# Expert routing in 13 VectorE operations with two fp32r parts, a broadcast selection column, and another order of steps

## The edit

The routing of one sequence takes 13 VectorE operations and not 18. The two top-8 searches are issued one behind the other, then the two replacements, and a wait may look back over one operation. Taken scores are marked with -3e38, and one operation compares with the mark and multiplies by the score; another scales by 2.826 and by the inverse sum. The result is split in two fp32r parts and not in three bf16 ones, so the transpose, its copy and the selection matmul are in fp32 and fp32r. The selection matrix shrinks from 80 x 2048 bf16 to 80 x 16 fp32: it is loaded with the router's inputs, GpSimd makes an fp32r copy of it (step "pick"), and each matmul reads one column broadcast to 128. All steps of the plan have new places; the diff shows those of the second layer that have to do with the routing, and the ends.

```diff
-PARTS = 3
+PARTS = 2
...
 TIMETABLE = {
-    "w1": (64, 91, 92, 93, 119, 120),
-    "qk1": (131, 140, 142, 146, 167, 175, 176, 179, 200, 203, 220, 221, 237, 238, 256, 258),
-    "S1": (143, 147, 155, 166, 177, 190, 195, 210, 214, 224, 234, 243, 249, 260, 270, 277),
-    "E1": (144, 149, 156, 180, 181, 196, 197, 216, 217, 228, 232, 244, 252, 263, 269, 282),
-    "D1": (151, 154, 163, 185, 186, 201, 202, 215, 223, 231, 239, 246, 250, 271, 274, 281),
-    "T1": (153, 159, 172, 188, 194, 209, 213, 222, 230, 242, 248, 259, 266, 276, 278, 286),
-    "V1": (170, 171, 182, 198, 199, 218, 219, 229, 245, 254, 255, 272, 273, 283, 284, 290),
-    "P1": (235, 236, 295, 300),
-    "norm_attn1": (240, 241, 302, 303),
-    "turn2": (247, 313),
-    "gates": (253, 319),
-    "route": (251, 257, 268, 275, 279, 280, 320, 328, 340, 342, 357, 358),
-    "combT": (285, 371),
-    "cb": (298, 304, 312, 325, 336, 337, 359, 360, 379, 380, 399, 400, 417, 422, 430, 446),
-    "yT": (395, 447),
-    "y": (416, 460),
-    "norm_ffn1": (461, 462),
+    "w1": (62, 63, 119, 120, 121, 170),
+    "qk1": (132, 138, 147, 161, 162, 181, 183, 194, 202, 203, 207, 208, 212, 213, 255, 261),
+    "S1": (141, 146, 156, 169, 180, 193, 201, 206, 215, 226, 233, 242, 249, 258, 265, 271),
+    "E1": (140, 151, 155, 171, 179, 197, 198, 209, 214, 230, 231, 243, 251, 260, 263, 273),
+    "D1": (149, 150, 167, 182, 185, 196, 205, 211, 216, 236, 237, 253, 254, 264, 266, 272),
+    "T1": (154, 159, 173, 188, 191, 204, 210, 219, 225, 241, 246, 257, 262, 269, 274, 280),
+    "V1": (163, 172, 184, 199, 200, 217, 218, 227, 232, 250, 252, 267, 268, 278, 289, 290),
+    "P1": (239, 240, 293, 304),
+    "norm_attn1": (247, 248, 297, 306),
+    "turn2": (256, 316),
+    "gates": (279, 320),
+    "route": (275, 276, 277, 284, 285, 286, 323, 326, 337, 351, 352, 353),
+    "combT": (295, 367),
+    "pick": (114,),
+    "cb": (298, 299, 305, 329, 338, 355, 356, 364, 381, 382, 403, 413, 414, 427, 439, 448),
+    "yT": (391, 459),
+    "y": (456, 461),
+    "norm_ffn1": (462, 463),
 }
...
-        combT = sb("combT", [ROUTED, TOKENS], BF16)
+        combT = sb("combT", [ROUTED, TOKENS], F32R)
         RC = QT * EXPERTS
-        e_neg, one_plus, score, select, left, taken, picked, scaled, rest, rest2 = (
-            sb(n, [P, SEQS, RC]) for n in ("e_neg", "one_plus", "score", "select", "left", "taken", "picked", "scaled",
-                                           "rest", "rest2"))
+        e_neg, one_plus, score, select, left, picked, scaled = (
+            sb(n, [P, SEQS, RC]) for n in ("e_neg", "one_plus", "score", "select", "left", "picked", "scaled"))
         best = sb("best", [P, SEQS, QT * TOP])
         total, inv_total = sb("total", [P, SEQS, QT]), sb("inv_total", [P, SEQS, QT])
-        parts = sb("parts", [P, TILES, ROUTED], BF16)
+        parts = sb("parts", [P, TILES, ROUTED])
+        pick_in, pick = sb("pick_in", [ROUTED, EXPERTS]), sb("pick", [ROUTED, EXPERTS], F32R)
...
+                            (pick_in[:, :], d["pick"])):
...
-            sp.wait_ge(*normed.after(("norm_ffn0", SEQS - 1)))
-            sp.dma_start(pick[:, :], d["pick"]).then_inc(route_loaded, 16)
...
-                    to = bank.bitcast(BF16)
                     for n, t in enumerate(tiles_of(s)):
-                        mm = pe.transpose(to[0:ROUTED, n * P:(n + 1) * P], parts[:, t, :], ident16[:, :])
+                        mm = pe.transpose(bank[0:ROUTED, n * P:(n + 1) * P], parts[:, t, :], ident[:, :])
...
+                        pe.wait_ge(pick_ready, 1)
                         pe.wait_ge(*o1_ready.after(last_v1))
 
                     if (older := comb_full.before(step, 2)):
                         pe.wait_ge(*h_ready.after(("mix", older[1], older[2] + 1)))
                     for m in range(2):
-                        mm = pe.matmul(comb_of(s, n + m), pick[:, (n + m) * P:(n + m + 1) * P], combT[:, cols], start=True,
+                        mm = pe.matmul(comb_of(s, n + m), pick[:, n + m:n + m + 1].broadcast_to([ROUTED, P]), combT[:, cols], start=True,
...
-                    act.activation(combT[:, s * SEQ:(s + 1) * SEQ], bank.bitcast(BF16)[0:ROUTED, 0:SEQ], ACT.Copy)\
+                    act.activation(combT[:, s * SEQ:(s + 1) * SEQ], bank[0:ROUTED, 0:SEQ], ACT.Copy)\
...
-            def chained(ins):
-
+            def stepped(ins):
                 nonlocal route_count
                 route_count += 1
                 ins.then_inc(route_steps, 1)
-                dve.wait_ge(route_steps, route_count)
+
+            def settled(back=0):
+                dve.wait_ge(route_steps, route_count - back)
                 dve.sem_inc(passed, 1)
+
+            def chained(ins):
+                stepped(ins)
+                settled()
...
+                        part = [slice(t * EXPERTS, (t + 1) * EXPERTS) for t in range(QT)]
+                        top = [slice(t * TOP, (t + 1) * TOP) for t in range(QT)]
                         for t in range(QT):
-                            part, top = slice(t * EXPERTS, (t + 1) * EXPERTS), slice(t * TOP, (t + 1) * TOP)
-                            chained(dve.max(best[:, s, top], select[:, s, part]))
-                            chained(dve.match_replace(left[:, s, part], best[:, s, top], select[:, s, part], MASKED))
+                            stepped(dve.max(best[:, s, top[t]], select[:, s, part[t]]))
+                        for t in range(QT):
+                            settled(QT - 1)
+                            stepped(dve.match_replace(left[:, s, part[t]], best[:, s, top[t]], select[:, s, part[t]], TAKEN))
+                        settled()
                     elif n == 2:
-                        chained(dve.tensor_tensor(taken[:, s, :], left[:, s, :], select[:, s, :], ALU.not_equal))
-                        chained(dve.tensor_tensor(picked[:, s, :], score[:, s, :], taken[:, s, :], ALU.mult))
+                        chained(dve.scalar_tensor_tensor(picked[:, s, :], left[:, s, :], TAKEN, score[:, s, :], ALU.is_equal,
+                                                         ALU.mult))
                         chained(dve.tensor_reduce(total[:, s, :], by_tile(picked), AX, ALU.add))
                     elif n == 3:
                         chained(dve.reciprocal(inv_total[:, s, :], total[:, s, :]))
-                        chained(dve.tensor_tensor(by_tile(picked), by_tile(picked),
-                                                  inv_total[:, s, :].unsqueeze(2).broadcast_to([P, QT, EXPERTS]), ALU.mult))
-                        chained(dve.tensor_scalar(scaled[:, s, :], picked[:, s, :], ROUTE_SCALE, None, ALU.mult))
+                        chained(dve.scalar_tensor_tensor(by_tile(scaled), by_tile(picked), ROUTE_SCALE,
+                                                         inv_total[:, s, :].unsqueeze(2).broadcast_to([P, QT, EXPERTS]),
+                                                         ALU.mult, ALU.mult))
                     elif n == 4:
 
-                        for m, (whole, after) in enumerate(((scaled, rest), (rest, rest2), (rest2, None))):
-                            part = parts[:, s * QT:(s + 1) * QT, m * EXPERTS:(m + 1) * EXPERTS]
-                            chained(dve.tensor_copy(part, by_tile(whole)))
-                            if after is not None:
-                                chained(dve.tensor_tensor(by_tile(after), by_tile(whole), part, ALU.subtract))
+                        hi, lo = (parts[:, s * QT:(s + 1) * QT, m * EXPERTS:(m + 1) * EXPERTS] for m in range(PARTS))
+                        chained(dve.tensor_copy(hi.bitcast(F32R), by_tile(scaled)))
+                        chained(dve.tensor_tensor(lo.bitcast(F32R), by_tile(scaled), hi, ALU.subtract))
...
+                elif kind == "pick":
+                    pool.wait_ge(route_loaded, 48)
+                    pool.tensor_copy(pick[:, :], pick_in[:, :]).then_inc(pick_ready, 1)
...
-    picked = (row < SPLIT) & (row % EXPERTS == np.arange(EXPERTS * P)[None, :] // P)
+    picked = (row < SPLIT) & (row % EXPERTS == np.arange(EXPERTS)[None, :])
...
-        "pick": picked.astype(ml_dtypes.bfloat16),
+        "pick": picked.astype(np.float32),
```

More of the change, by code:

```diff
@@ L30 @@
 MASKED = -1e30
+TAKEN = -3e38
 WIN = 64
@@ L133, in all_steps @@
         "we": each(range(ALL)), "turn2": each(seqs), "gates": each(seqs), "route": each(seqs, ROUTE_STEPS),
-        "combT": each(seqs), "cb": [x for x in experts if x[1] < EXPERTS and x[1] % 2 == 0], "up": experts, "mix": experts,
+        "combT": each(seqs), "pick": [()], "cb": [x for x in experts if x[1] < EXPERTS and x[1] % 2 == 0], "up": experts, "mix": experts,
         "hi": experts, "dn": experts, "yT": each(seqs), "y": each(seqs), "norm_ffn1": each(seqs),
@@ L142 @@
 TIMETABLE = {
-    "rms": (0, 16),
-    "scale": (1, 25),
-    "mem": (4, 47),
[15 rows of a table removed]
[L161 to L167, removed]
[13 rows of a table removed]
-    "gates": (253, 319),
```

(31 more changed lines are left out.)

## The computation

```python
x = layernorm(x + L0_attn(x)); x = layernorm(x + L0_ffn(x))      # windowed attention; fp4 quantised FFN
x = layernorm(x + L1_attn(x)); x = layernorm(x + L1_ffn(x))      # attention with position bias; experts

def L1_ffn(x):                                      # E = 16 experts, K = 8 taken
    gates = einsum('bsd,ed->bse', x, gate_w)
    scores = sigmoid(gates)
    sel_scores = scores + expert_bias
    _, inds = top_k(sel_scores, K)
    selected = take_along_axis(scores, inds, axis=-1)
    selected = selected / selected.sum(axis=-1, keepdims=True) * 2.826
    combine = einsum('bske,bsk->bse', one_hot(inds, E), selected)
    h = silu(einsum('bsd,eid->bsei', x, w_gate)) * einsum('bsd,eid->bsei', x, w_up)
    y = einsum('bsed,bse->bsd', einsum('bsei,edi->bsed', h, w_down), combine)
    g, u = x @ shared_gate_w.T, x @ shared_up_w.T
    return y + (silu(g) * u) @ shared_down_w.T
```

## Where the time went without the edit

| | before |
|---|---|
| time, median of 2 runs | 229.77 us |
| time of the profiled execution | 231.39 us |
| its span, slowest core (4) | 229.6 us |
| spans of the 8 cores | 222.2 to 229.6 us |
| granted TensorE clock, mean of the span, core 4 | 0.974 |
| busy TensorE / VectorE / ScalarE / GpSimd | 203.6 / 162.4 / 147.3 / 78.9 us |
| chain that ended last | TensorE 50%, ScalarE 19%, VectorE 14%, issue 8% |

### Profiler output for the unedited kernel

The page is one execution under the profiler, slowest core; times in us unless marked ns, Lnnn a source line. Parts: engine busy times, 40 slices in busy tenths (PEclk is TensorE's granted clock), DMA queues, the critical chain, the costliest instruction groups (busy, mean ns, idle before and its releaser), DMA issues.

```text
span 229.6 us, 5298 instructions; the slowest of 8 cores (222.2 to 229.6 us)
## 1 busy us (share of the span) xinstructions
PE 203.6 (89%) x1835; PEld 165.7 (72%) x1835; DVE 162.4 (71%) x557; ACT 147.3 (64%) x401; POOL 78.9 (34%) x102
## 2 busy tenths in 40 slices
PE   7799985998998877899899999989879998999980
PEld 6666775996866775567577678867547997999970
DVE  1346993548867648989988688888871687776844
ACT  3366671526698422897939999597977395575640
POOL 2064200633260551200511804303101854475771
PEclk9999996799999999999999999999997999999998
DMA  5895599997000007000000344200000000000001
GB/s 118 172 163 156 59 129 203 201 205 130 4 0 3 3 1 288 10 3 0 0 4 0 103 141 122 72 3 3 3 0 0 0 3 1 0 3 1 3 1 46
DMA packets 9594, 13.53 MB, mean 59 GB/s; under 512 B 2480, under 2 KB 7056, under 8 KB 9568
## 3 DMA queue, kind: packets, MB, share of 16 engines
q1 hardware_dynamic: 9280, 12.67, 25.7%
q10 hardware_dynamic: 288, 0.52, 1.1%
HBM read 12.41 MB, written 0.79 MB: 57 GB/s over the span
## 4 chain that ended last, share of the span: by engine, by line
PE 50%; ACT 19%; DVE 14%; issue 8%; DMA 3%; SPq 3%; POOL 2%; DVEq 0%; POOLq 0%; ACTq 0%
ACT e L948 8%; PE shared L678 7%; PE outs L656 4%; DMA raw<-in_w_qkv 3%; PE shared L550 3%; DVE e L1090 3%; PE turned L639 3%; DVE e L1078 3%; ACT pT L915 3%; PE shared L552 3%; PE shared L551 3%; PE scores L552 2%; PE scores L551 2%; PE scores L550 2%; PE shared L665 2%
## 5 line engine op out<-in xcount | busy, mean ns | idle before, releaser
L948 ACT ACTIVATE e<-e,neg_max 128x256 f32<-128x256 f32 x64 | 31.7, 500 | 4.2 <-DVE neg_max L1078 4.2
L915 ACT ACTIVATE pT<-turned 128x512 f32<-128x512 f32 (+1 forms) x48 | 26.2, 592 | 7.6 <-PE turned L751 5.2
L1298 POOL TENSOR_TENSOR h_lo<-pT,h_hi 128x256 fp32r<-128x256 f32 x34 | 24.5, 737 | 14.6 <-ACT h_hi L986 14.2
L1078 DVE CUSTOM_DVE_ANT_0 e<-scores,bias 128x256 f32<-128x256 f32 x64 | 23.2, 419 | 3.8 <-PE scores L735 3.1
L550 PE MATMUL shared<-xT_hi,w_hi 128*128 128x256 f32 x64 | 20.2, 316 | 3.2 <-DVE xT_lo L1031 1.2
L1090 DVE TENSOR_SCALAR e<-e,inv_sum 128x256 f32<-128x256 f32 x64 | 20.5, 362 | 1.1
L751 PE MATMUL turned<-ident,e 128*128 128x128 f32 x128 | 17.7, 277 | 2.3 <-DVE e L1090 1.6
L986 ACT ACTIVATE h_hi<-pT 128x256 fp32r<-128x256 f32 x34 | 13.5, 416 | 8.8 <-DVE pT L1210 6.5
L1266 POOL TENSOR_TENSOR w_lo<-raw,w_hi 128x384 fp32r<-128x384 f32 x8 | 7.9, 1007 | 31.9 <-ACT w_hi L883 31.9
L751 PEld LDWEIGHTS turned<-ident,e 128*128 128x128 f32 x128 | 14.1, 141 | 6.2 <-DVE e L1090 4.1
L735 PE MATMUL scores<-kT,qT 64*128 64x256 f32 x128 | 18.1, 401 | 0.3 <-DVE neg_max L1078 0.2
(11 more groups left out here) (199 smaller groups left out, 569.8 us busy)
## 6 DMA issues: line engine op xcount, KB each, us to landing
bias<-line_scratch SPq DMA_DIRECT2D x8, 384.0 KB, 11.5
raw<-in_w_qkv SPq DMA_DIRECT2D x10, 256.0 KB, 8.8
raw<-in_experts SPq DMA_DIRECT2D x3, 576.0 KB, 4.3
raw<-in_experts SPq DMA_DIRECT2D x2, 768.0 KB, 4.9
w_out<-in_w_out SPq DMA_DIRECT2D x2, 512.0 KB, 4.8
raw<-in_w_qkv ACTq DMA_DIRECT2D x2, 256.0 KB, 4.8
line_scratch<-ffn_hT SPq DMA_DIRECT2D x1, 511.0 KB
pick<-in_pick SPq DMA_DIRECT2D x1, 320.0 KB, 5.5
```

Source lines behind the costliest of these rows:

```text
L915: act.activation(pT[0:rows, b, part], turned[0:rows, part], ACT.Copy).then_inc(ready.sem, 1)
L948: ins = act.activation(part, part, ACT.Exp, bias=neg_max[:, b, c:c + 1], scale=-1.0, accum_out=prob_sum[:, b, c:c + 1])
L1078: dve.tensor_tensor_reduce(e[:, b, c * SEQ:(c + 1) * SEQ], scores[:, par, qt * SEQ:(qt + 1) * SEQ], bias[:, half * HALF + 2 * pair + par, ...
L1298: pool.tensor_tensor(h_lo[:, g % RING, :], h[:, g % 3 * SEQ:(g % 3 + 1) * SEQ], h_hi[:, g % RING, :].bitcast(F32), ALU.subtract).then_inc( ...
```

## On the chip

Run time went down by 3.5%.

| | before | after |
|---|---|---|
| time, median | 229.77 us (10 runs) | 222.18 us (11 runs) |
| ratio, 95% interval | | 0.9653, 0.9616 to 0.9691 |
| time of the profiled execution | 231.39 us | 221.79 us |
| its span, slowest core | 229.6 us | 220.0 us (core 1) |
| spans of the 8 cores | 222.2 to 229.6 us | 216.1 to 220.0 us |

The ratios compare only runs in which neither half of the chip was slowed and which lie within 1.5% of the fastest run of their kernel, so that some rest on few runs.

The account below looks back on a forecast made before the run. TensorE was taken to bound the kernel from 180 us, with VectorE leading from about 155 to 172 us. 229.8 - 3.3 given back + 0.2 for transposes = 226.7, said as 226.5 us, range 221.5 to 231.5.

Parts of the forecast that it names:

- TensorE bounds the kernel from 180 us on: Second layer: TensorE full at 180-190 and 210-220 us; VectorE leads about 155-172 us, first sequence's routing between softmax passes.
- TensorE can give back only what it lost between 160 and 180 us: Ceiling on the gain: about 2.7 us idle plus 1.7 us low clock, together 4.4; three quarters taken, 3.3 us.
- The order of all other stages changes too: New places of all other steps: no term in the sum, only a wider range.
- The second sequence's share: Second sequence's five fewer routing operations, 1.7 us, lie where TensorE is full and pay little.
- Five operations at 0.34 us are 1.7 us less: Each sequence's routing on VectorE: 18 operations become 13, at 0.34 us start to start, 1.7 us less.
- The selection matmuls cost nothing, the transposes 0.2 us: Added on TensorE: 32 selection matmuls 276 to 281 ns, nothing; four transposes 220 to about 280 ns, 0.2 us.
- The slower side that I named: Routing block too late before the combination transpose: 4.4 us with TensorE idle, clock falling, 234 us; chance 0.09 of over 2% slower.

## Looking back

### Why the prediction was right in its direction and wrong in its size

**The main cause of the 7.6 us** is the new timetable together with the shorter routing chain; neither is worth much alone. The timetable ends the last layer's attention earlier: from the end of the first layer, its last value matmul started after 59.6 us before and after 52.8 us in the changed kernel, and also after 52.8 us with the new timetable and the old 18 operations. Moving only the first sequence's routing behind the softmax passes gave 57.4 us, so most of this is the order of the other steps. A part is only moved work: eight transposes (1.1 us) now stand ahead of that stretch, and from the last value matmul to the last output projection it takes 6.9 us and not 5.1, with 16 matmuls more. What follows depends on the chain. The routing now stands in one block in front of the combination transpose. Its 13 operations run for 5.44 us, while TensorE does a transpose step, value and expert matmuls and an output projection; TensorE reaches the combination transpose just when the routing is ready. The old 18 operations took 8.05 us there, TensorE stood idle for 2.5 us, and the kernel took 0.993 of the time before; with the new operations in the old order it took 0.998; with both, 0.965. Five useless operations put into the chain of the changed kernel brought it to 0.986, and the first routing put back between the softmax passes brought it to 0.993.

About 2.5 of the 7.6 us are on the slowest core alone: it lagged 4.2 us behind the median core before and 1.7 us after, and the lag was small in every kernel with the new timetable and large in every one with the old. No experiment takes this apart from the rest of the timetable.

Point by point:

- "TensorE bounds the kernel from 180 us on, and before it the softmax passes on VectorE do, with the routing between them." Right about the softmax passes: with only the first routing moved behind them, the last value matmul of the attention started 2.2 us earlier, counted from the end of the first layer. Too strong about the rest: I read 180 to 190 and 210 to 220 us, where TensorE is full, but on the same core it is idle for 1.04 us between 190 and 200 us, in one wait for VectorE, which had just done a piece of the second routing. Core 4 before:

```profile
190.00:200.00 10.00, 8.96 (x74) 8.43 (x72) 7.28 (x28) 5.32 (x16) 4.83 (x7) 1.00 0.00 1
```

- "TensorE can give back only what it lost between 160 and 180 us, 2.7 us idle and 1.7 us of clock, and I take three quarters, 3.3 us." **This is the step that failed.** The ceiling was set over 20 us of one core, but the loss was spread over the whole attention stage, the expert stage and the cores. From the end of the first layer to the last output projection TensorE was idle for 5.1 us before and 1.8 after; 1.5 us of this came before 150 us, ahead of any routing. That stretch took 64.7 us before and 59.7 after on cores that kept their clock, and half of the cores needed another 1.1 us before, by a clock drop that none has now. The expert stage gave 1.3 us more, and the slowest core's smaller lag about 2.5 us, which may hold some of that clock drop and for which I had no term at all.
- "The order of all other stages changes too; I find no term for that." This was a missing term, not only a wider range. With the new operations and the late routing in an otherwise old order, the stretch up to the last output projection took 63.5 us, no less than with the new operations alone (63.2 us); the other 3.8 us come only with the rest of the order. Which step's new place brings them wasn't tried. That I had the direction right is partly luck: the term that I left out carries most of the gain, and the move of the routing, which I did price, made the kernel slower with the old operations and changed neither stage by more than 0.3 us with the new ones.
- "The second sequence's share lies where TensorE is full and pays little." The expert stage became 1.3 us shorter (42.4 to 41.1 us), since TensorE was idle there for 2.0 us before and for 1.0 us after; with the new operations alone, in the old order, it was already 1.1 us shorter. The five useless operations cost it 1.7 us. A stage that is full on average held a wait of its own.
- "Five operations at 0.34 us are 1.7 us less." Only in a quiet stretch. Before, the 18 operations of the first sequence took 5.6 us of VectorE in four pieces on one core; the 13 take 5.44 us, because the block now overlaps with GpSimd. Beside the 8.05 us that 18 take in that same place, the saving is 2.6 us.
- "The selection matmuls cost nothing, the transposes 0.2 us." Nearly: 0.3 and 0.2 us.
- The slower side that I named, a routing block that comes too late and leaves TensorE idle with its clock falling, is real, but needs the old chain: with 18 operations in the late place of the old order the kernel took 1.025 of the time before (235 us), with 13 it took 0.982, on three runs. I gave 0.34 us for each of 13 operations without laying the block beside what TensorE has to do meanwhile. In the changed kernel the transpose comes 7.7 us after the first gate matmul, with 7.0 us of TensorE work between them, and the routing is ready after 7.5 us; that comparison would have told that the block just fits.

What stays open: which of the other steps' new places shortens the attention stage; why the slowest core lags less; and why the end of the kernel, behind the last transposes, takes 1.5 us longer than before (7.1 against 5.6 us), which takes back a part of the gain.

### What to carry to other kernels

A chain of small dependent operations on one engine is priced by where it stands: compare its length with the work that the waiting engine has left until it needs the result, and look at the two changes, place and length, as one. Take the idle time that a reordering can give back from the whole stage that it touches, not from the two slices where it shows most; and compare stages by their length on every core, as the ends of a stage hide behind differences of several us in where it starts. A saving of operations in a chain counts when the chain is what the other engine waits for, and here it then also kept the clock up on the cores that had the gap. Where the time is that of the slowest of several cores, follow the median core and the slowest one apart: here a third of the gain was in the second alone.

### What the runs showed of the hardware that was not expected

**Small VectorE operations grow four- to fivefold beside GpSimd.** In the kernel after, GpSimd ran five subtractions back to back:

```profile
164.22 4.85 POOL L1272 TENSOR_TENSOR w_lo<-raw,w_hi 128x384 fp32r<-128x384 f32 x5 [3.75 <-ACT w_hi L879]
```

Within them the first sequence's cast to fp32r took 0.78 us and the subtraction behind it 0.82 us; the second sequence's, at 186.7 us, took 0.18 and 0.19 us. The old 18 operations in the same place had operations of 0.97, 0.81 and 0.77 us for 0.18 to 0.19 elsewhere, and five plain copies took 3.34 us in all, 0.70 us from start to start. The reduction (0.19 us) and the reciprocal (0.17 us) among them were not held up. The Trainium skill, SBUF — State Buffer, "Who interferes with whom", says that VectorE operations with two SBUF inputs, and copies, casts and scalar operations in a two-port mode, share a port pair with GpSimd that is locked for a whole instruction, while a reduction does not contend. The durations agree, as each of these five operations of 0.77 us or more ends within 0.1 us of the end of a GpSimd subtraction, if the five are taken as 0.97 us each (4.85 / 5).

**A short gap on TensorE costs clock on some cores and not on others.** In the kernel before every core had the same two waits of TensorE, 0.9 and 0.6 us, around the first combination transpose, but behind them the granted clock fell on four of the eight only (averages of 0.69 to 0.97 over 5 us, a part at 1.2 GHz in place of 2.4), and those took 1.1 us longer over the same work. With the first routing late and 18 operations long it fell on six. In the kernel after, where TensorE goes on to that transpose without a wait, it fell on none between 155 and 190 us. The time is that of the slowest core, so a gap that costs clock on half of the cores can cost the kernel all of it: the slowest core of the profiled execution before, core 4, was one of the four.
